# Attention kernel: six of 64 exponential units a body on VectorE instead of five, side work to GpSimd, a ring through all bodies

## The chip, the cores and the metric

The kernel runs on one NeuronCore of a Trainium2 chip. The metric is the time of one execution on the device in microseconds. All arithmetic is float32.

## The reference, cut to what matters

The program is a layer norm and a small gated network (phase a), an attention over 16 "wavelength" channels (phase b), and the same network again (phase c). The attention is what the change is about:

```python
Q, K, V = proj(Wq, bq), proj(Wk, bk), proj(Wv, bv)       # 32 batches, 256 tokens, 16 heads of 8
def wl_step(acc, wl):                                     # 16 channels
    cpm, iw = wl
    m = cpm[None, :, None, None]
    scores = jnp.einsum('bhqd,bhkd->bhqk', Q * m, K * m) * SCALE
    scores = scores * jnp.cos(KERR * scores * scores)
    attn = jax.nn.softmax(scores, axis=-1)
    return (acc + jnp.einsum('bhqk,bhkd->bhqd', attn, V) * iw, None)
acc, _ = jax.lax.scan(wl_step, acc0, (cos_pm, interference_weights))
return jnp.einsum('bse,ef->bsf', (acc / WL_CHANNELS) ..., Wo) + bo
```

The cosine is one for these inputs to within float32, which the kernel establishes at its start. The scores of a channel are then the plain scores times a number that depends on channel and head alone, so the raw scores are made once and exponentiated 16 times with another scale.

## The kernel before, in words

The attention works in 32 **bodies**. A body is one quad of four batches and one group of four heads; eight quads times four groups. Its 64 exponential **units** are one head and one channel each, a tile of 128x2048. They are taken in 32 **cells** of two channels of one head (16 cells for the pair of heads h=0, 16 for h=1). The engines have these parts:

- **ScalarE** (line 831) exponentiates the scaled scores `st` into a ring `ex` of four slots, one instruction a unit. Both units of a cell must be multiplied by the values before their slots are free.
- **VectorE** does one of the two units of five cells a body, those in `OFFLOADED = (6, 14, 18, 26, 30)`, into a fifth slot. A unit is six passes over 128x2048: I (scores to an integer that is the float's exponent and mantissa, L1017), M (mantissa mask, L1023), Q (L1027), W (L1031), E (exponent mask, L1035), e (L1038). `PASSES_IN` says in which cell each stands. M also waits until TensorE has read the unit before it.
- **TensorE** multiplies `ex` by the values (L916; for offloaded units also L924, the power times a constant), and between the cells does **bursts**: the projections k, q, v of the next body, its natural scores for the row maxima (nat), the turning of the maxima (peak), the scores themselves (st0 for h=0, st1 for h=1), and for the body before the turn and the output projection (wo). `AT` says in which cell each burst stands. A burst's two banks are emptied by VectorE in `evacuate`.
- **The fold** on VectorE: every second cell a bank of results is transposed into `turned` (L1050). After every fourth transpose come the reciprocals of the row sums (L1055), their product with the channels' weights (gain, L1059), and in the next cells `weight` (L1068) and `tree` (L1077 to L1088), which sums the channels.
- **VectorE** also copies the values of the next body over (`stage_v`, L1096 and L1099) and the output weights (`stage_wo`, L1091).
- **GpSimd** does nothing in the bodies; in phases a and c it copies and normalises (L534, L260).

The ring of four slots starts anew with each body: 59 units of ScalarE do not divide by four, so the table of turns is padded with one empty turn behind cell 30. The order on every engine is written out by hand from the tables, and the bodies run as body 0, a loop of five times six bodies, and the last body:

```python
TURNS = []
for _c in range(CELLS):
    TURNS += [_c] if _c in OFFLOADED else [_c, _c]
    if _c == OFFLOADED[-1]:
        TURNS += [None] * (len(OFFLOADED) % 4)
```

Ahead of the bodies stands a **prologue** that makes body 0's operands with nothing beside it: k, q, v, eight nat bursts, peak, four st bursts. Ahead of phase a a block of its own (`load_phase`) loads the inputs and computes the channel numbers; a barrier stands between it and the norm.

Of the kernel before, what the change touches and what calls it, by code (L numbers as in the profile page):

```python
# [73 lines left out]
def load_phase(nc, s, x_in, params_in, early_in):  # L74

    with ExitStack() as ctx:
# [12 lines left out]
        block = ctx.enter_context(nc.Block())  # L89
        x_tiles = x_in.rearrange("b (u p) f -> p (b u) f", p=P)  # L90

        @block.sync
        def _(sp):
# [7 lines left out]
        @block.vector  # L101
        def _(dve):
# [31 lines left out]
            for k in range(2):  # L134
# [19 lines left out]
                                    ALU.mult).then_inc(step, 1)  # L154
            dve.wait_ge(params_loaded, 16)
# [6 lines left out]
            dve.wait_ge(step, 19)  # L162

        @block.tensor
        def _(pe):
            pe.wait_ge(ones_set, 2)
            pe.wait_ge(squares_ready, 1)
            nc.tensor.matmul(psum[:, 0:2 * P], scratch[:, 0:P], scratch[:, P:3 * P], start=True,
                             stop=True).then_inc(sums_ready, 1)

        @block.scalar
        def _(act):
            act.wait_ge(angle_ready, 1)
            nc.scalar.activation(angle[:, 1, :], angle[:, 0, :], ACT.Sin).then_inc(sine_ready, 1)
            act.wait_ge(sine_ready, 1)
# [125 lines left out]
def norm_phase(nc, s, tag, normed, wait_load):  # L301

    with ExitStack() as ctx:
        psum = ctx.enter_context(nc.psum_tensor(f"ln_psum_{tag}", [P, 4, BANK], F32))
        norm = Norm(nc, ctx, s, tag, psum, 0, normed)
        block = ctx.enter_context(nc.Block())

        @block.vector
        def _(dve):
            for g in range(NORM_GROUPS + 1):  # L310
                if g < NORM_GROUPS:
                    if wait_load:
                        dve.wait_ge(s.x_loaded[g * s.x_chunks // NORM_GROUPS], 16)
                    norm.moments_of(dve, g)
                if g:
                    norm.scalars(dve, g - 1)

        @block.scalar
        def _(act):
            for g in range(NORM_GROUPS + 2):  # L320
# [14 lines left out]
        def _(pe):  # L335
            for g in range(NORM_GROUPS):
# [3 lines left out]
def ffn_phase(nc, s, tag, normed, out):  # L340
# [5 lines left out]
    with ExitStack() as ctx:  # L346
# [194 lines left out]
        def _(dve):  # L541
# [61 lines left out]
            for k in range(4):  # L603
                last_cycle(STEPS - 4 + k, k)
                if norm:
                    dve.wait_ge(x_ready, k + 1)
                    for g in (2 * k, 2 * k + 1):
                        norm.moments_of(dve, g)
                        if g:
                            norm.scalars(dve, g - 1)  # L610
            if norm:
                norm.scalars(dve, NORM_GROUPS - 1)
# [18 lines left out]

UNROLL = 6
# [6 lines left out]
OFFLOADED = (6, 14, 18, 26, 30)  # L639
PASSES_IN = (  # L640
    (("I", 0), ("M", 0), ("Q", 0),), (("W", 0),), (), (("E", 0), ("e", 0),),
    (("I", 1),), (), (), (("M", 1), ("Q", 1),),
    (("W", 1), ("E", 1),), (), (), (("e", 1),),
# [817 lines left out]
```

## Time and profile before

| | us |
|---|---|
| median of three runs | 3857.13 (3854.08 to 3861.48) |
| the profiled execution | 3858.6 |
| its span | 3856.8 |
| attention, first to last exponential | 243.0 to 3678.7 |
| ScalarE busy | 3606.8 (94%) |
| VectorE busy | 3523.4 (91%) |
| TensorE busy | 3193.0 (83%) |
| GpSimd busy | 114.0 (3%) |

The profile gives for each engine the busy time, for each line of the program the number and mean duration of its instructions, and what ended the idle time before them. The order of time comes from the timeline: start, length, engine, line, output and input of each instruction, equal neighbours merged, with the idle time ahead in brackets. The granted clock of TensorE is at its upper level (2.4 GHz) in the bodies.

### The profile page before, as it was taken

To read this page: it belongs to the slowest core of one execution; us is meant where nothing else is said; L and a number is where in the kernel's file an instruction comes from. 1 tells how busy PE (TensorE), PEld (TensorE's weight loads), DVE (VectorE), ACT (ScalarE), POOL (GpSimd) and SP (SyncE) were. 2 spreads that over 40 slices of the span, in tenths; PEclk is the share of its full clock that TensorE was granted. 3 is DMA by queue.
4 is the path that set the end of the run, shared out by engine and by line. 5 is a ranking of instruction groups with operands and counts; after the bars stand their busy time and mean duration, and the time that the engine had idled before them with its cause. 6 is when DMAs were issued, how large, how long until landed. Compare 5 with 4: busy or idle time off the path is not lost. (4 is left out here: it accounts for less than half of the span.)

```text
span 3856.8 us, 69766 instructions
## 1 busy us (share of the span) xinstructions
PE 3193.0 (83%) x26062; PEld 1249.5 (32%) x26062; DVE 3523.4 (91%) x3828; ACT 3606.8 (94%) x2272; POOL 114.0 (3%) x147
## 2 busy tenths in 40 slices
PE   6778888888888888888888888888888888888668
PEld 3443233333333333333333333333333332333234
DVE  4769999999999999999999999999999999999856
ACT  5559999999999999999999999999999999999955
POOL 2410000000000000000000000000000000000022
PEclk9879999999999999999999999999999999999979
DMA  2000000000000000000000000000000000000001
GB/s 55 1 22 1 8 8 8 8 8 8 9 8 8 1 8 8 9 9 8 8 8 8 8 2 8 8 8 8 8 8 9 8 8 1 8 8 1 1 1 44
DMA packets 26433, 36.28 MB, mean 9 GB/s; under 512 B 1248, under 2 KB 21728, under 8 KB 26080
## 3 DMA queue, kind: packets, MB, share of 16 engines
q1 hardware_dynamic: 26080, 31.56, 2.5%
q8 instruction: 223, 3.65, 0.4%
q14 instruction: 130, 1.06, 0.1%
HBM read 10.58 MB, written 4.19 MB: 4 GB/s over the span
## 5 line engine op out<-in xcount | busy, mean ns | idle before, releaser
L831 ACT ACTIVATE ex<-st 128x2048 f32<-128x2048 f32 x1888 | 3404.1, 1896 | 67.3 <-DVE st L987 35.7
L916 PE MATMUL att_psum<-ex,v_now 128*32 128x512 f32 x16384 | 1969.3, 600 | 546.9 <-ACT ex L831 526.5
L916 PEld LDWEIGHTS att_psum<-ex,v_now 128*32 128x32 f32 x16384 | 434.9, 109 | 1733.1 <-issue 983.8
L1050 DVE STREAM_TRANSPOSE turned<-att_psum 128x512 f32<-128x512 f32 x512 | 356.3, 705 | 21.6 <-issue 6.7
L987 DVE COPY st<-att_psum 128x1024 f32<-128x1024 f32 x256 | 304.1, 1218 | 16.9 <-PE att_psum L882 13.3
L975 DVE TENSOR_REDUCE peak<-att_psum 128x4 f32<-128x1024 f32 x256 | 306.8, 1219 | 10.4 <-PE att_psum L867 10.2
L867 PE MATMUL att_psum<-km,qs 32*128 32x256 f32 x2048 | 276.2, 399 | 0.5 <-DVE peak L975 0.5
L882 PE MATMUL att_psum<-qs,km 32*128 32x256 f32 x2048 | 273.9, 400 | 1.7 <-DVE qs L980 1.4
L882 PEld LDWEIGHTS att_psum<-qs,km 32*128 32x128 f32 x2048 | 190.3, 190 | 157.4 <-issue 90.6
L867 PEld LDWEIGHTS att_psum<-km,qs 32*128 32x128 f32 x2048 | 182.6, 187 | 174.6 <-issue 127.4
L1027 DVE SCALAR_TENSOR_TENSOR ex<-frac 128x2048 f32<-128x2048 f32 x96 | 220.1, 2292 | 3.3
L1038 DVE SCALAR_TENSOR_TENSOR ex<-ex,frac 128x2048 f32<-128x2048 f32 x96 | 220.0, 2292 | 3.3
L1031 DVE SCALAR_TENSOR_TENSOR frac<-frac,bits 128x2048 f32<-128x2048 f32 x96 | 219.7, 2288 | 2.2
L1023 DVE TENSOR_SCALAR frac<-bits 128x2048 uint32<-128x2048 uint32 x96 | 117.6, 1225 | 58.8 <-PE att_psum L924 57.7
L1068 DVE TENSOR_TENSOR turned<-turned,gain 128x1024 f32<-128x1024 f32 x128 | 156.4, 1222 | 2.2
L1077 DVE TENSOR_TENSOR turned<-turned 128x544 f32<-128x544 f32 (+1 forms) x256 | 148.7, 581 | 4.4
L1027 DVE SCALAR_TENSOR_TENSOR ex<-bits 128x2048 f32<-128x2048 f32 x64 | 146.7, 2292 | 2.2
L1038 DVE SCALAR_TENSOR_TENSOR ex<-ex,bits 128x2048 f32<-128x2048 f32 x64 | 146.4, 2288 | 1.1
L1031 DVE SCALAR_TENSOR_TENSOR bits<-bits,frac 128x2048 f32<-128x2048 f32 x64 | 145.3, 2271 | 1.1
L853 PE MATMUL att_psum<-rows,gp 128*128 128x512 f32 x256 | 128.7, 627 | 6.1 <-DMA rows<-ft 6.1
L1055 DVE RECIPROCAL sums<-turned 128x128 f32<-128x128 f32 x128 | 122.1, 954 | 4.4
L1017 DVE TENSOR_SCALAR bits<-st,chan_bits 128x2048 uint32<-128x2048 f32 x96 | 120.9, 1259 | 4.8 <-DVE ex L1038 4.6
(158 smaller groups left out, 2352.4 us busy)
## 6 DMA issues: line engine op xcount, KB each, us to landing
rows<-ft SPq DMA_DIRECT2D x32, 512.0 KB, 3.2
gp<-in_groups_dram SPq DMA_DIRECT2D x32, 163.0 KB, 2.2
x<-in_x_dram SPq DMA_DIRECT2D x8, 512.0 KB, 7.5
out_dram<-x SPq DMA_DIRECT2D x4, 1024.0 KB, 5.1
params<-in_params_dram SPq DMA_DIRECT2D x1, 632.0 KB, 6.7
early<-in_early_dram SPq DMA_DIRECT2D x1, 392.0 KB, 3.3
```

Of the source, the lines that this page charges most:

```text
L831: nc.scalar.activation(ex[:, turn % 4].rearrange("p b k q -> p (b k q)"), st[:, pair, c % HPP].rearrange("p b q -> p (b q)"), ACT.Exp, sca ...
L867: ins = nc.tensor.matmul(psum[:, slot + jj, qc * SEQ:(qc + 1) * SEQ], qs[strip, b, qc * P:(qc + 1) * P], km[strip, b, :], start=(qc == 0), ...
L882: ins = nc.tensor.matmul(psum[:, slot + jj, kc * SEQ:(kc + 1) * SEQ], km[strip, b, kc * P:(kc + 1) * P], qs[strip, b, :], start=(kc == 0), ...
L916: ins = nc.tensor.matmul(psum[STRIP * b:STRIP * (b + 1), bank, :], v_now[:, b, kc, h * HPP + jj, :], ex[:, slots[0]:slots[1] + 1:slots[1] ...
L975: ins = nc.vector.tensor_reduce(to, banks.rearrange("p j (c q) -> p j c q", c=2), AX.X, ALU.max, negate=True)
L987: ins = nc.vector.tensor_copy(st[:, h, :, b, :], banks)
L1027: nc.vector.scalar_tensor_tensor(out=e, in0=m, scalar=QM, in1=m, op0=ALU.add, op1=ALU.mult).then_inc(pass_done, 1)
L1031: nc.vector.scalar_tensor_tensor(out=m, in0=m, scalar=QW, in1=power, op0=ALU.add, op1=ALU.mult).then_inc(pass_done, 1)
L1038: nc.vector.scalar_tensor_tensor(out=e, in0=e, scalar=QQ, in1=m, op0=ALU.add, op1=ALU.mult).then_inc(vec_exp_done, 1)
L1050: nc.vector.transpose(turned[:, 2 * (g % 4):2 * (g % 4) + 2].rearrange("p w c s -> p (w c s)"), psum[:, PV + g % 4, :]).then_inc(pv_used, 1)
L1068: nc.vector.tensor_tensor(both, both, gain[:].rearrange("p w c (j o) -> p (w c) j o", o=1) .to_broadcast([P, 64, HPP, HD]), ALU.mult).then ...
L1077: nc.vector.tensor_tensor(flat[:, 0:n8, 0:HPP * V1 - 1], flat[:, 0:n8, 0:HPP * V1 - 1], flat[:, n8:2 * n8, 0:HPP * V1 - 1], ALU.add).then_ ...
```

## The change

1. `OFFLOADED` has six cells, (4, 10, 14, 20, 26, 30), so ScalarE does 58 units a body and VectorE six. `PASSES_IN` and `AT` are rewritten to match.
2. The pass I of each unit goes to GpSimd, ahead of it a small `mark` that carries the waits. It may start when the scores are there and VectorE has ended the unit before. M waits for it on a new semaphore `int_done`.
3. The gain and `weight` of the fold go to GpSimd, in the cell of the reciprocals; `tree` stays on VectorE two cells later.
4. `stage_v` and `stage_wo` go to GpSimd (as products with a constant and a copy). VectorE's write of the next values now waits until they are copied.
5. The ring no longer starts anew: 4 x 58 turns divide by four, so the slot of a turn depends on the body's place among four (`phase`). The loop runs six times over four bodies; four are written out on either side.
6. The prologue makes only what pair h=0 needs (four nat, peak for half of the partitions, four st, then v). The other four nat and two small peaks (`natx`, `peakx`) move into body 0, cells 0 to 2.
7. The load block is merged into the norm of phase a, with no barrier between. In the last cycles of phase a's network VectorE does the scalars of a pair of norm groups one step later.

```diff
-OFFLOADED = (6, 14, 18, 26, 30)
+OFFLOADED = (4, 10, 14, 20, 26, 30)
...
+TURNS = [c for c in range(CELLS) for _ in range(1 if c in OFFLOADED else 2)]
+assert GROUPS * len(TURNS) % 4 == 0
...
+def slot_of(turn, phase):
...
+    return (phase * len(TURNS) + turn) % 4
...
-AT = (("st1", (1, 1, 2, 3)), ("k", (4,)), ("q", (5,)), ("turn", (7,)), ("v", (8,)), ("wo", (9,)),
-      ("nat", (10, 11, 12, 12, 16, 17, 20, 20)), ("peak", (22,)), ("st0", (24, 24, 28, 28)))
+AT = (("st1", (1, 1, 2, 3)), ("k", (3,)), ("q", (6,)), ("turn", (7,)), ("v", (8,)), ("wo", (9,)),
+      ("nat", (12, 13, 15, 16, 17, 19, 20, 23)), ("peak", (24,)), ("st0", (25, 25, 26, 28)))
...
-PROLOGUE = ([("k", 0), ("q", 0), ("v", 0)] + [("nat", (n // BPQ, n % BPQ)) for n in range(PAIRS * BPQ)] +
-            [("peak", 0)] + [("st", (0, b)) for b in range(BPQ)])
+PROLOGUE = ([("k", 0), ("q", 0)] + [("nat", (0, b)) for b in range(BPQ)] + [("peak", 0)] +
+            [("st", (0, b)) for b in range(BPQ)] + [("v", 0)])
...
+                def to_integer(i, order, first, last, phase):
...
+                    if not zero(unit):
+                        pool.wait_ge(vec_exp_done, unit)
+                        pool.wait_ge(int_done, unit * 2)
+                    nc.gpsimd.tensor_tensor(mark[:], one[:], one[:], ALU.mult).then_inc(int_done, 1)
+                    k = phase * (HPG * WL) + (h * HPP + c % HPP) * WL + w
+                    nc.gpsimd.tensor_scalar(whole[:], st[:, h, c % HPP].rearrange("p b q -> p (b q)"), s.chan_bits[:, k:k + 1],
+                                            float(EXP_TOP), ALU.mult, ALU.add).then_inc(int_done, 1)
...
+                    pool.wait_ge(sums_ready, i * 4 + (half + 1))
...
+                    nc.gpsimd.tensor_tensor(both, both, gain[:].rearrange("p w c (j o) -> p (w c) j o", o=1)
+                                            .to_broadcast([P, 64, HPP, HD]), ALU.mult).then_inc(fold_step, 1)
...
-                    if name == "I":
...
+                    if name == "M":
+                        dve.wait_ge(int_done, unit * 2 + 2)
```

The order of the instructions shows what this moves at three places. First VectorE in the middle of a body of the kernel before, from the reciprocals of a fold's quarter:

```order
L1055 RECIPROCAL sums<-turned 128x128 [waits pv_used]
L1057 REGISTER_ALU
L1059 TENSOR_TENSOR gain<-sums,iw 128x128 [waits z_ready]
L951 REGISTER_ALU
L975 TENSOR_REDUCE peak<-att_psum 128x2x2 [waits work_ready]
L1068 TENSOR_TENSOR turned<-turned,gain 128x64x2x8 [waits fold_step]
L1037 REGISTER_ALU
L1038 SCALAR_TENSOR_TENSOR ex<-ex,bits 128x2048 [waits pass_done]
```

The gain and the weighting are VectorE's own and stand between its other work. Then VectorE at the same quarter of the fold in the changed kernel (cells 10 and 11), up to the first step of the tree:

```order
L1160 RECIPROCAL sums<-turned 128x128 [waits pv_used]
L1124 ISA
L1127 REGISTER_ALU [waits vec_exp_done,int_done]
L1128 TENSOR_SCALAR frac<-bits 128x2048 [waits cell_done]
L1131 ISA
L1132 SCALAR_TENSOR_TENSOR ex<-frac 128x2048 [waits pass_done]
L1135 REGISTER_ALU
L1136 SCALAR_TENSOR_TENSOR frac<-frac,bits 128x2048 [waits pass_done]
L1139 REGISTER_ALU
L1140 TENSOR_SCALAR bits<-bits 128x2048 [waits pass_done]
L1142 REGISTER_ALU
L1143 SCALAR_TENSOR_TENSOR ex<-ex,frac 128x2048 [waits pass_done]
```

Gain and weighting are gone, and right behind the reciprocals come the five passes of a unit in one piece; the integer pass is no longer among them. Last, GpSimd over the same cells of the changed kernel, where the kernel before has nothing:

```order
L843 TENSOR_TENSOR mark<-one 128x1 [waits int_done]
L845 TENSOR_SCALAR bits<-st,chan_bits 128x2048
L854 ISA
L856 TENSOR_TENSOR gain<-sums,iw 128x128 [waits z_ready]
L859 ISA
L860 TENSOR_TENSOR turned<-turned,gain 128x64x2x8 [waits fold_step]
L878 REGISTER_ALU
L832 TENSOR_TENSOR wo_now<-params,one 33x128 [waits work_used]
```

The integer pass for the unit in cell 14 stands behind them, so it is queued behind the weighting.

## Rows read from the trace of the kernel before

**Rows 1.** The page: busy us, share of the span, instructions of each engine.
```profile
PE 3193.0 (83%) x26062; PEld 1249.5 (32%) x26062; DVE 3523.4 (91%) x3828; ACT 3606.8 (94%) x2272; POOL 114.0 (3%) x147
```
**Rows 2.** Timeline of ScalarE in the bodies: start, length, instruction, count, [idle before].
```profile
243.00 7.31 ACT L831 ACTIVATE ex<-st 128x2048 f32<-128x2048 f32 x4 [35.71 <-DVE st L987]
...
561.76 106.34 ACT L831 ACTIVATE ex<-st 128x2048 f32<-128x2048 f32 x59 [0.64 <-PE att_psum L916]
668.74 106.34 ACT L831 ACTIVATE ex<-st 128x2048 f32<-128x2048 f32 x59 [0.64 <-PE att_psum L916]
...
1008.56 91.93 ACT L831 ACTIVATE ex<-st 128x2048 f32<-128x2048 f32 x51 [3.73 <-PE att_psum L916]
...
3674.95 3.71 ACT L831 ACTIVATE ex<-st 128x2048 f32<-128x2048 f32 x2 [0.56 <-PE att_psum L916]
```
**Rows 3.** One body by engine: stretch, busy us (instructions) of PE, PEld, DVE, ACT, POOL.
```profile
3461.00:3568.00 107.00, 90.65 (x780) 34.22 (x776) 103.51 (x101) 106.35 (x59) 0.00 (x0) 1.00 0.00 1
```
**Rows 4.** Groups by line, whole trace: count, busy us, mean ns, idle before.
```profile
L1027 DVE SCALAR_TENSOR_TENSOR ex<-frac 128x2048 f32<-128x2048 f32 x96 | 220.1, 2292 | 3.3
L1031 DVE SCALAR_TENSOR_TENSOR frac<-frac,bits 128x2048 f32<-128x2048 f32 x96 | 219.7, 2288 | 2.2
L1068 DVE TENSOR_TENSOR turned<-turned,gain 128x1024 f32<-128x1024 f32 x128 | 156.4, 1222 | 2.2
L1017 DVE TENSOR_SCALAR bits<-st,chan_bits 128x2048 uint32<-128x2048 f32 x96 | 120.9, 1259 | 4.8 <-DVE ex L1038 4.6
L1023 DVE TENSOR_SCALAR frac<-bits 128x2048 uint32<-128x2048 uint32 x96 | 117.6, 1225 | 58.8 <-PE att_psum L924 57.7
L924 PE MATMUL att_psum<-bits,v_const 128*32 128x256 f32 x1536 | 100.8, 379 | 0.0
L1059 DVE TENSOR_TENSOR gain<-sums,iw 128x128 f32<-128x128 f32 x128 | 37.4, 292 | 4.4
L1096 DVE COPY v_now<-v_next 128x512 f32<-128x512 f32 x64 | 25.7, 402 | 0.0
L1099 DVE TENSOR_SCALAR v_const<-v_next 128x256 f32<-128x256 f32 x64 | 18.2, 285 | 0.0
```
**Rows 5.** Timeline of VectorE in one body: the wait of M.
```profile
2229.49 1.23 DVE L1023 TENSOR_SCALAR frac<-bits 128x2048 uint32<-128x2048 uint32 x1 [1.51 <-PE att_psum L924]
```
**Rows 6.** Timeline of phases a and c: GpSimd alone and beside VectorE.
```profile
20.68 2.23 POOL L260 TENSOR_SCALAR normed_a<-x,ln_rstd_a,ln_shift_a 128x128 f32<-128x128 f32 x5 [20.23 <-DVE ln_shift_a L236]
...
77.00 1.89 POOL L534 COPY normed_a<-fresh_a  x1 [35.35 <-DVE fresh_a L574]
...
113.94 2.29 DVE L588 SCALAR_TENSOR_TENSOR x<-fresh_a,x  x1
...
114.16 3.83 POOL L534 COPY normed_a<-fresh_a  x1 [7.74 <-DVE fresh_a L574]
...
166.89 0.23 DVE L553 SCALAR_TENSOR_TENSOR coef_a<-th_a,ffn_consts,gc_base_a 128x16 f32<-128x16 f32 x1
167.16 2.29 DVE L559 TENSOR_TENSOR prod_a<-normed_a,coef_a 128x2048 f32<-128x2048 f32 x1
...
167.04 2.57 POOL L260 TENSOR_SCALAR ln_normed_a_next<-x,ln_rstd_a_next,ln_shift_a_next 128x128 f32<-128x128 f32 x1 [20.16 <-DVE ln_shift_a_next L236]
...
3822.73 3.83 POOL L534 COPY normed_c<-fresh_c  x1 [5.87 <-DVE fresh_c L574]
...
3826.29 0.30 DVE L553 SCALAR_TENSOR_TENSOR coef_c<-th_c,ffn_consts,gc_base_c 128x16 f32<-128x16 f32 x1 [1.48 <-ACT th_c L495]
```
**Rows 7.** Timeline of VectorE outside the bodies: start of the norm, of the scalars, the nat evacuations.
```profile
15.82 1.65 DVE L219 BATCH_NORM_STATS2 ln_stats_a<-x 128x6 f32<-128x128 f32 x8 [6.07 <-PEq L76]
...
166.53 0.20 DVE L234 RECIPROCAL ln_rstd_a_next<-ln_std_a_next 128x8 f32<-128x8 f32 x1 [10.33 <-ACT ln_std_a_next L227]
...
218.10 3.69 DVE L975 TENSOR_REDUCE peak<-att_psum 128x4 f32<-128x1024 f32 x3 [0.51 <-PE att_psum L867]
...
229.46 1.23 DVE L975 TENSOR_REDUCE peak<-att_psum 128x4 f32<-128x1024 f32 x1 [0.48 <-PE att_psum L867]
```

More of the change, by code:

```diff
@@ L71, with __init__ @@
     pass
[L74 to L76 removed]
+class Load:
+    def __init__(self, nc, ctx, s, x_in, params_in, early_in):
         def sem(name):
@@ L690, in plan_of @@
                 plan[c].append(("st", (1, n)))
+            elif kind == "natx":
+                plan[c].append((kind, (1, n)))
+            elif kind == "peakx":
+                plan[c].append((kind, n))
             elif kind == "st0" and not last:
@@ new lines, in _, with body @@
+                pool.wait_ge(zeros_set, 5 + HPG)
+                for h in range(PAIRS):
+                    stage_v(h, PROLOGUE.index(("v", 0)) + 1)
+                def body(i, first, last, phase):
+                    n0 = bursts_before(i)
+                    for c in range(CELLS):
+                        if c == 5 and not first:
+                            pool.wait_ge(cell_done, i * CELLS)
+                            stage_v(1, n0)
+                        if c == 21 and not last:
+                            pool.wait_ge(cell_done, i * CELLS + PAIR_CELLS)
+                            stage_v(0, n0 + (place("v", 0, first, last) + 1))
+                        if c == 11:
+                            if not first:
+                                pool.wait_ge(work_used, n0 + (place("wo", 0, first, last) + 1))
+                            stage_wo(phase)
+                        if c == 2 and not first:
+                            weight(i - 1, 3)
+                        elif c % 8 == 2 and c > 2:
+                            weight(i, c // 8 - 1)
+                        for name, order in PASSES_IN[c]:
+                            if name == "I":
+                                to_integer(i, order, first, last, phase)
@@ L788, in _ @@
+                body_loop(pool, body)
+                weight(BODIES - 1, 3)
         @block.sync
@@ L930, in _, with body @@
                     burst(kind, k, n, 2 * (n % 2), -1, False, False)
-                def body(i, first, last):
+                def body(i, first, last, phase):
                     n0, u = bursts_before(i), 0
@@ L1106, in _, with body @@
                     evacuate(kind, k, n, 2 * (n % 2), -1, False, False)
-                for h in range(PAIRS):
-                    stage_v(h, PROLOGUE.index(("v", 0)) + 1)
-                def body(i, first, last):
+                def body(i, first, last, phase):
                     n0, u = bursts_before(i), 0
```

245 lines of the change are left out of this document (122 added, 123 removed), and 7 rows, old and new, of the table PASSES_IN.

## The prediction

> **What bounds the kernel now.** I read the page's busy table first [rows 1]: ScalarE 94%, VectorE 91%, TensorE 83% of the span, GpSimd 3%. These are averages over three phases, so next the timeline of ScalarE in the bodies [rows 2]. It shows the frame of everything: from the first exponential at 243.00 us to the end of the last at 3678.66 us are 3435.7 us, or 107.36 us for each of 32 bodies. In a usual body ScalarE works 106.34 us on 59 units without a hole, waits 0.64 us for TensorE where the ring starts anew, and goes on; body to body that is 668.74 - 561.76 = 106.98 us. A unit takes 106.34/59 = 1.802 us. What is missing to 107.36 are a few longer waits such as the 3.73 us at 1008.56. So ScalarE sets the pace of the bodies. One body by engine [rows 3] shows who is near behind: of 107.00 us VectorE is busy 103.51, TensorE 90.65. VectorE has 3.5 us a body over, and 1.51 of these are one wait of pass M for TensorE [rows 5]; the other 2.0 are small gaps between its 101 instructions, which stay. VectorE thus needs 103.5 + 2.0 = 105.5 us a body. A unit can't be moved to it as it stands: the change must first take work off it.
>
> **ScalarE's part.** 58 units instead of 59 and no restart of the ring: 58 x 1.802 = 104.5 us a body, 2.9 us less than 107.36. That is the floor of the changed body, and it is the whole prize: 32 x 2.86 = 91 us.
>
> **VectorE's part.** Removed from a body, by the mean durations of [rows 4]: five passes I, 5 x 1.26 = 6.3 us; four weightings, 4 x 1.22 = 4.9; four gains, 4 x 0.29 = 1.2; the copies of values, 2 x (0.40 + 0.29) = 1.4. Sum 13.8 us. Added: passes M, Q, W, E, e of a sixth unit. M is 1.23, Q 2.29, W 2.29 [rows 4]; E is the same kind of mask as M and e the same form as Q, so 2 x 1.23 + 3 x 2.29 = 9.3 us. The net is -4.5 us, so VectorE needs 105.5 - 4.5 = 101.0 us against a floor of 104.5: 3.5 us a body are over if nothing new makes it wait. TensorE gets the products of one more unit, 100.8/96 = 1.05 us [rows 4], on top of 90.65; it stays at 88% and its bursts still fit between cells.
>
> **GpSimd's part.** It did nothing here; now it has 25 instructions a body: six integer passes with their marks, four gains, four weightings, four value copies, one copy of weights. The trace has no integer pass on it. A copy of 128x2048 took 1.89 us, five tensor_scalars of 128x128 took 2.23 us, 0.45 each [rows 6]. By the first an integer pass costs 1.9 us, by the second 16 x 0.45 = 7.2. Most of the 0.45 is the start of an instruction, as the copy proves by its sixteenfold size at four times the price, so I take 2.0 and 0.3 for the mark. The weighting has two inputs over 1024 elements: 0.95 us by the copy, 3.6 by eight small ones; I take the middle, 2.2. The Trainium skill (GPSIMD Engine Reference, section 3.1, Elementwise) gives 4497 ns for a two-input add of 2048 elements, so 2.25 us for half of them; the sum would not move. All of it: 6 x 2.3 + 4 x (2.2 + 0.4) + 4 x 0.7 + 0.3 = 27 us a body, a quarter of its time. As a load that is nothing. What matters is where its results are waited for, and what it does to VectorE's access to SBUF.
>
> **Where a result comes late.** In the kernel before, VectorE weights between its other instructions and reads the result when it likes. In the changed order of cells 10 and 11 it goes from the reciprocals straight into M, Q, W, E, e, 9.3 us in one piece, and behind it waits one reduce (1.2 us) and then the tree. The rows say how GpSimd fares beside such a piece [rows 6]: the copy that takes 1.89 us alone took 3.83 when it met a scalar_tensor_tensor of VectorE (from 113.94 us), and a 0.45 us instruction took 2.57 beside the product of 167.16. VectorE's product still took its 2.29 us. So I expect the weighting to end only 2 to 3 us behind the piece, and the tree to wait 1.5 us for it. The same happens at two more places: in cell 21 (values and the integer pass of unit 4 are queued behind the second weighting, M waits) and in cell 5 (the integer pass of unit 1 is queued behind the weighting of the body before). That is 3 x 1.5 = 4.5 us. At the other two units that start behind st or x evacuations, 3 to 5 us that read PSUM, the pass is hidden whole. VectorE's own loss I take from the only row in which it came upon a running copy: 0.30 us (at 3826.29) for an instruction that takes 0.23 (at 166.89) [rows 6], so 0.07; with three such meetings a body 0.2 us. Bounds: nothing is late (0), or each of the eleven large instructions costs its own length (14, a rival below). I take 4.7 us. Of this 3.5 are covered by what VectorE has over; 1.2 come on top of the floor. **Body: 104.5 + 1.2 = 105.7 us.**
>
> **Outside the bodies** [rows 7]. Load merged: the norm starts at 15.82 us after 6.07 us of idle time for a barrier; the idle time goes, -6 (bounds -4 and -6; what is late next is the first part of x). Scalars one step later: VectorE sat 10.33 us before 166.53 waiting for ScalarE's root; it can do a last cycle in that time, but GpSimd, which normalises behind it, starts no earlier; I take -7 (0 and -10). Prologue: the eight nat evacuations last from 218.10 to 230.69, 12.6 us; four of them go and v moves behind, -7. Body 0 pays some back, since the values and the first integer pass then run on GpSimd before M may start (about 5 us) and natx stands before st1: I take -5 for both (+3 and -8). Sum -18 us (-7 and -24).
>
> **The sum**, against the profiled execution's 3858.6 us: 3858.6 - 18 + 32 x (105.7 - 107.36) = 3858.6 - 18 - 53 = 3787.5. This execution lies 1.5 us over the median of the three runs, so the forecast is 3786 us.
>
> **Rivals.** (1) All hidden. The late results fit in VectorE's 3.5 us, ScalarE is never held: 3858.6 - 18 - 91 = 3749. For it: before the change ScalarE kept its pace in spite of VectorE at 97%. Against: the new plan leaves M of unit 2 to the start of TensorE's cell 14 about one unit's passes, so a wait there reaches TensorE at once.
> (2) VectorE is held by GpSimd: the slower side. If an instruction of GpSimd that has been let in keeps VectorE out for its whole length, each one that stands ready at a gap between two dependent passes costs that length. At the three quarters of the fold that run into passes: 3 x (2.2 + 0.3); integer passes that reach into a tree: 3 x 1.8; values 1. That is 14 us, VectorE needs 101 + 14 = 115 us a body and is the bound: 3840.6 + 32 x 7.7 = 4087 us. It decides from 6.9 us a body on, for 101.0 + 6.9 = 107.9 is the body at which the 18 us outside are eaten up. For it: GpSimd's own delays in [rows 6] are as long as VectorE's instruction, so access is given whole, not shared. Against: VectorE's own loss there is 0.07 us, though that instruction came 0.27 us before the copy's end (3822.73 + 3.83). The Trainium skill (SBUF, State Buffer, Who interferes with whom) says that of the two the one that starts second is fully blocked, and counts two-input VectorE instructions among those that meet GpSimd's reads. By that rule the changed kernel is slower, at this rival's 4087 or somewhat under; the trace agrees for GpSimd's side and has no row for the other with a long instruction.
> (3) A mix: VectorE loses some 8 us a body, 109 us, 3893 us.
> (4) The change does not do what it says: the ring still waits. It would show as 0.6 us holes in ScalarE's row and cost 32 x 0.6 = 20 us on (1); it lies inside the range.
>
> **Chances.** Forecast, some late results (3765 to 3850): 0.38. All hidden (3742 to 3765): 0.24. About even, within 7.7 us, which is the 0.2% that a measurement of this kernel can tell from no change: 0.05. Slower by (3) or (2), 3865 to 4090: 0.33. Since both signs have weight, the likeliest case alone has 3765 to 3850. The range must leave out no more than two in ten: from 3745, the hidden case, to 3990, which takes in (3) and the lower half of (2).
>
> **What would show it.** ScalarE's row should read 58 units in 104.5 us and go on with no wait at the start of a body. Right or wrong by step: the integer pass on GpSimd near 2.0 us when alone and under 4.5 beside VectorE; the weighting near 2.2; the tree's first step with an idle time of 1 to 2 us ahead of it, released by GpSimd; passes Q, W, e still at 2.29 us. If those means rise to 2.5 us or more, or VectorE is busy near 100% of a body while ScalarE waits for TensorE several times in it, rival (2) is what happens. If ScalarE has no waits, it is (1). The norm should start near 9.7 us and the first exponential some 18 us before 243. The forecast is wrong above all if GpSimd's instructions are longer than taken, for they stand in one queue: at 4 us an integer pass that queue delays M in most cells.

## The result, and the profile after

| | before | after |
|---|---|---|
| median, us | 3859.31 (3854.08 to 3861.51, 4 runs) | 4024.88 (4020.81 to 4027.30, 4 runs) |
| ratio | | 1.0434 (95%: 1.0417 to 1.0452) |
| span of the profiled execution | 3856.8 | 4024.0 |

The changed kernel is 166 us slower. The forecast was 3786 us and missed both the size and the sign: the time lies above its range, and rival (2), VectorE held by GpSimd, is what happened. In this and every later section a ratio is to the kernel before, measured again beside that run (its medians lie between 3858.7 and 3861.6 us). The page's busy table of the kernel after, beside [rows 1]:

```profile
PE 3342.1 (83%) x26582; PEld 1312.6 (33%) x26582; DVE 3732.6 (93%) x3414; ACT 3567.2 (89%) x2239; POOL 1359.9 (34%) x949
```

VectorE executes 414 instructions fewer than before and is busy 209 us longer. ScalarE's work fell as planned and its share fell to 89%: it waits. Its timeline after, as in [rows 2] (start, length, instruction, count, idle time before):

```profile
223.44 7.31 ACT L932 ACTIVATE ex<-st 128x2048 f32<-128x2048 f32 x4 [28.16 <-DVE st L1102]
...
562.87 1.91 ACT L932 ACTIVATE ex<-st 128x2048 f32<-128x2048 f32 x1 [1.61 <-DVE st L1102]
566.13 52.45 ACT L932 ACTIVATE ex<-st 128x2048 f32<-128x2048 f32 x29 [1.35 <-PE att_psum L1031]
620.95 1.91 ACT L932 ACTIVATE ex<-st 128x2048 f32<-128x2048 f32 x1 [2.37 <-PE att_psum L1031]
...
675.17 1.92 ACT L932 ACTIVATE ex<-st 128x2048 f32<-128x2048 f32 x1 [1.70 <-DVE st L1102]
```

The first exponential starts 19.6 us earlier than in [rows 2]. The wait for `st` comes once a body, at 562.87 and 675.17, so a body takes 112.3 us there; from the first exponential to the end of the last, at 3843.31, it is 3619.9/32 = 113.1 us against 107.36. That is 32 x 5.76 = 184 us lost in the bodies, less the 19.6 won ahead of them: 165 of the 167 us between the two spans. One body by engine, as in [rows 3]:

```profile
1000.00:1113.00 113.00, 96.51 (x800) 36.26 (x796) 110.79 (x88) 105.32 (x59) 39.60 (x25) 0.95 0.02 7
```

VectorE is busy 110.79 of 113.00 us and is now the bound. GpSimd is busy 39.6 us instead of the 27 forecast, and the granted clock reads 0.95 instead of 1.00. Which of VectorE's instructions grew, the groups by line show. Of before, those that [rows 4] doesn't have:

```profile
L1038 DVE SCALAR_TENSOR_TENSOR ex<-ex,bits 128x2048 f32<-128x2048 f32 x64 | 146.4, 2288 | 1.1
L1077 DVE TENSOR_TENSOR turned<-turned 128x544 f32<-128x544 f32 x128 | 91.7, 717 | 0.1
L1083 DVE TENSOR_TENSOR att<-turned 128x128 f32<-128x128 f32 x64 | 18.7, 293 | 2.2
```

The same work after, and GpSimd's groups:

```profile
L1143 DVE SCALAR_TENSOR_TENSOR ex<-ex,bits 128x2048 f32<-128x2048 f32 x96 | 273.3, 2846 | 2.2
L1136 DVE SCALAR_TENSOR_TENSOR bits<-bits,frac 128x2048 f32<-128x2048 f32 x96 | 269.8, 2810 | 1.1
L1132 DVE SCALAR_TENSOR_TENSOR ex<-frac 128x2048 f32<-128x2048 f32 x96 | 264.9, 2759 | 2.2
L1143 DVE SCALAR_TENSOR_TENSOR ex<-ex,frac 128x2048 f32<-128x2048 f32 x96 | 222.4, 2316 | 3.3
L1168 DVE TENSOR_TENSOR turned<-turned 128x544 f32<-128x544 f32 x128 | 198.2, 1549 | 3.4 <-POOL turned L860 3.4
L1174 DVE TENSOR_TENSOR att<-turned 128x128 f32<-128x128 f32 x64 | 68.9, 1076 | 2.2
L860 POOL TENSOR_TENSOR turned<-turned,gain 128x1024 f32<-128x1024 f32 x128 | 429.8, 3357 | 10.0
L845 POOL TENSOR_SCALAR bits<-st,chan_bits 128x2048 uint32<-128x2048 f32 x96 | 197.6, 2058 | 0.0
```

Three of the six forms of the two-input passes rose by about half a microsecond each, and the tree's first sum doubled. By body: passes 3 x (0.56 + 0.52 + 0.47) = 4.6 us, first sums 4 x (1.549 - 0.717) = 3.3, quarter results 2 x (1.076 - 0.293) = 1.6; with the rest of the tree and the masks 10.5 us that no row of before had. That a mean rose by 0.5 us hides how: single instructions do not grow by 0.5. The timeline of VectorE and GpSimd after, at two meetings:

```profile
1057.04 1.33 DVE L1128 TENSOR_SCALAR frac<-bits 128x2048 uint32<-128x2048 uint32 x1 [0.23 <-PE att_psum L1031]
1057.37 2.89 POOL L860 TENSOR_TENSOR turned<-turned,gain 128x1024 f32<-128x1024 f32 x1
1058.41 4.00 DVE L1132 SCALAR_TENSOR_TENSOR ex<-frac 128x2048 f32<-128x2048 f32 x1
...
1068.74 1.97 POOL L845 TENSOR_SCALAR frac<-st,chan_bits 128x2048 uint32<-128x2048 f32 x1
1069.46 2.30 DVE L1168 TENSOR_TENSOR turned<-turned 128x544 f32<-128x544 f32 x2
```

At the first the weighting stands ready behind the mask. The mask ends at 1058.37, the weighting is let in and ends at 1060.26; pass Q, whose start is recorded at 1058.41, ends at 1062.41, which is 2.15 us behind the weighting's end, about one whole pass. So Q did not run slower; it could go on only when GpSimd had ended. The mask ahead of it had kept the weighting out in turn: 2.89 us for what takes 2.03 undisturbed (experiment 10). At the second the integer pass is already running, and the two tree sums that take 0.717 + 0.445 = 1.16 us take 2.30.

### The profile page after: what moved, and what is told of

Same layout as the page of the kernel before. It is cut to its first block and busy times, and to the rows that moved or that the text cites. A ratio compares the mean times of both kernels' runs of the same rounds, so it can differ in the third digit from the quotient of the medians.

```text
span 4024.0 us, 68878 instructions
## 1 busy us (share of the span) xinstructions
PE 3342.1 (83%) x26582; PEld 1312.6 (33%) x26582; DVE 3732.6 (93%) x3414; ACT 3567.2 (89%) x2239; POOL 1359.9 (34%) x949
## 5 line engine op out<-in xcount | busy, mean ns | idle before, releaser
L1023 PE MATMUL att_psum<-ex,v_now 128*32 128x512 f32 x16384 | 2063.4, 623 | 521.1 <-ACT ex L932 285.5
L843 POOL TENSOR_TENSOR mark<-one 128x1 f32<-128x1 f32 x192 | 46.5, 242 | 1386.6 <-DVE ex L1143 1014.3
L856 POOL TENSOR_TENSOR gain<-sums,iw 128x128 f32<-128x128 f32 x128 | 167.6, 1309 | 976.6 <-DVE sums L1160 976.6
L860 POOL TENSOR_TENSOR turned<-turned,gain 128x1024 f32<-128x1024 f32 x128 | 429.8, 3357 | 10.0
L1143 DVE SCALAR_TENSOR_TENSOR ex<-ex,bits 128x2048 f32<-128x2048 f32 x96 | 273.3, 2846 | 2.2
L1168 DVE TENSOR_TENSOR turned<-turned 128x544 f32<-128x544 f32 (+1 forms) x256 | 266.0, 1039 | 7.8 <-POOL turned L860 3.4
L1136 DVE SCALAR_TENSOR_TENSOR bits<-bits,frac 128x2048 f32<-128x2048 f32 x96 | 269.8, 2810 | 1.1
L1132 DVE SCALAR_TENSOR_TENSOR ex<-bits 128x2048 f32<-128x2048 f32 x96 | 221.2, 2304 | 2.2
L845 POOL TENSOR_SCALAR bits<-st,chan_bits 128x2048 uint32<-128x2048 f32 x96 | 197.6, 2058 | 0.0
L845 POOL TENSOR_SCALAR frac<-st,chan_bits 128x2048 uint32<-128x2048 f32 x96 | 190.2, 1981 | 0.0
```

Of the source, the lines that this page charges most:

```text
L845: nc.gpsimd.tensor_scalar(whole[:], st[:, h, c % HPP].rearrange("p b q -> p (b q)"), s.chan_bits[:, k:k + 1], float(EXP_TOP), ALU.mult, AL ...
L860: nc.gpsimd.tensor_tensor(both, both, gain[:].rearrange("p w c (j o) -> p (w c) j o", o=1) .to_broadcast([P, 64, HPP, HD]), ALU.mult).then ...
L1023: ins = nc.tensor.matmul(psum[STRIP * b:STRIP * (b + 1), bank, :], v_now[:, b, kc, h * HPP + jj, :], ex[:, slots[0]:slots[1] + 1:slots[1] ...
L1132: nc.vector.scalar_tensor_tensor(out=e, in0=m, scalar=QM, in1=m, op0=ALU.add, op1=ALU.mult).then_inc(pass_done, 1)
L1136: nc.vector.scalar_tensor_tensor(out=m, in0=m, scalar=QW, in1=power, op0=ALU.add, op1=ALU.mult).then_inc(pass_done, 1)
L1143: nc.vector.scalar_tensor_tensor(out=e, in0=e, scalar=QQ, in1=m, op0=ALU.add, op1=ALU.mult).then_inc(vec_exp_done, 1)
```

## The experiments

Theory A: a two-input instruction of VectorE on SBUF and a reading one of GpSimd exclude each other, each for its whole length, and VectorE's dependent passes leave a gap in which a waiting GpSimd gets in. Rival B: GpSimd itself costs nothing; the loss is in the new plan of cells, in late results, or in six units being too many.

**1 and 2. GpSimd's work alone, in the kernel before.** Products of GpSimd in a tile of their own, that nobody waits for, are released when pass Q of each unit begins:

```diff
+                for order in range(len(OFFLOADED)):
+                    unit = i * len(OFFLOADED) + order
+                    pool.wait_ge(spare_done, unit + 1)
+                    pool.wait_ge(pass_done, unit * (PASS_COUNT - 1) + 2)
+                    nc.gpsimd.tensor_tensor(spare[:], spare[:], spare[:], ALU.mult).then_inc(spare_done, 1)
```

In the second kernel the product has one element and a memset of 128x1530, which reads nothing, follows it.

> The kernel before, unchanged in its own work (five units, all on VectorE), plus 160 two-input products of 128x1024 on GpSimd, one beside the pass Q of every unit, on a tile that nobody else reads and whose result nobody waits for. Theory A (GpSimd, once let in, keeps a VectorE instruction that needs the shared side of SBUF out for its whole length): the pass behind Q, W, goes from 2.29 to about 4.0 us in each of the 160 units; VectorE needs 105.5 + 5 x 1.7 = 114 us a body and the time is near 3859 + 32 x 6.7 = 4070 us. Theory B (VectorE has the right of way, the loss in the changed kernel came from results that are late): W stays at 2.29 us, since nobody waits for this result, and the time stays at 3859 us.

> As the run with the products, but GpSimd's instruction beside Q is a memset of 128x1530, about 1.4 us, behind a product of one element: it only writes. If what keeps VectorE out is any long instruction of GpSimd, W is longer by up to 1.4 us and the time near 3859 + 32 x 5 = 4020 us. If it is reading that collides, all passes stay at 2.29 us and the time at 3859 us, within 10.

Measured: with the product 4031.3 us, ratio 1.0439 (1.0409 to 1.0470); with the memset 3860.5 us, ratio 0.9997 (0.9986 to 1.0008). 160 products of 2 us that no one needs slow the kernel as much as the whole change under study. The expectation of theory A, 4070 us with W at 4.0 us every time, was too high: W is 3.87 us where the whole product is left to run and 3.34 in the mean. The timeline of VectorE in the kernel with the product:

```profile
2012.67 2.29 DVE L1038 SCALAR_TENSOR_TENSOR ex<-bits 128x2048 f32<-128x2048 f32 x1
2015.00 3.87 DVE L1042 SCALAR_TENSOR_TENSOR bits<-bits,frac 128x2048 f32<-128x2048 f32 x1
...
2051.23 2.29 DVE L1038 SCALAR_TENSOR_TENSOR ex<-frac 128x2048 f32<-128x2048 f32 x1
2054.72 2.36 DVE L998 COPY st<-att_psum 128x1024 f32<-128x1024 f32 x2 [1.20 <-PE att_psum L893]
2056.99 2.28 DVE L1042 SCALAR_TENSOR_TENSOR frac<-frac,bits 128x2048 f32<-128x2048 f32 x1
```

and of GpSimd:

```profile
2012.72 4.00 POOL L795 TENSOR_TENSOR spare<-spare 128x1024 f32<-128x1024 f32 x1 [19.03 <-DVE bits L1034]
...
2051.28 4.00 POOL L795 TENSOR_TENSOR spare<-spare 128x1024 f32<-128x1024 f32 x1 [14.51 <-DVE frac L1034]
```

The product starts 0.05 us behind Q, is kept out for the whole of Q, and works until 2016.72; W ends at 2018.87, again 2.15 us behind it. Q itself keeps its 2.29 us: who is first isn't touched. The second meeting shows another case: behind Q stands a copy from PSUM. It begins 0.56 us before the product ends and keeps its length (2.36 us for two), and W, behind it, meets no product and takes 2.28. So the next instruction isn't held whatever it is. Experiment 10 shows the same with the whole length of a weighting.

The memset is a true counterpart, because it too is running when W begins:

```profile
2017.68 2.30 POOL L795 TENSOR_TENSOR spare<-spare 128x1 f32<-128x1 f32 x1 [21.20 <-DVE frac L1035]
2019.92 1.37 POOL L796 MEMSET spare<- 128x1530 f32 x1
2019.96 2.29 DVE L1043 SCALAR_TENSOR_TENSOR frac<-frac,bits 128x2048 f32<-128x2048 f32 x1
```

It starts 0.04 us ahead of W, runs 1.37 us beside it, and W keeps 2.29 us. So a long instruction of GpSimd does not hold VectorE by its length alone; the one that reads does.

**3. The same product, half as long** (128x512).

> The kernel before with a product of GpSimd, in a tile of its own that nobody waits for, released as pass Q of each of the five units begins, as in the run with 128x1024, but of 128x512, half as long. There W rose from 2.29 to 3.34 us in the mean (3.87 where it was hit: 1.58 of a product of 2.03) and the kernel by 170 us. If VectorE is held as long as the product works, W falls to 2.29 + (1.02 - 0.45) = 2.86 where it is hit, about 2.67 in the mean, and the kernel to about 3920 us (3865 to 3925). If a meeting has a fixed price, W stays near 3.3 and the kernel near 4030. If it costs nothing below some length, 3860.

Measured: 3994.0 us, ratio 1.0341 (1.0320 to 1.0363).

```profile
1998.27 2.29 DVE L1038 SCALAR_TENSOR_TENSOR ex<-bits 128x2048 f32<-128x2048 f32 x1
2000.60 3.01 DVE L1042 SCALAR_TENSOR_TENSOR bits<-bits,frac 128x2048 f32<-128x2048 f32 x1
```

A hit W took 3.01 us, 0.86 less than with the product of twice the length: the price of a meeting goes by length, as A says, and a fixed price is refuted for the pass. The kernel's time however missed A's 3920 us (range to 3925) and lies nearer to the 4030 that stood for a fixed price: VectorE lost some 2.2 us a body (3 x 0.48 + 2 x 0.36, by the means 2768 and 2634 ns of L1042), the body grew by 4.2. In this run VectorE waited 87 us in all for the score burst ahead of L998, against 13 before, and the mean granted clock was 0.953 against 0.979. I read this as a pass that is late making TensorE late, and TensorE making VectorE wait in turn; how the 2.2 us become 4.2 is not shown, and it stays open.

**4. The weighting on a quarter of its blocks**, in the changed kernel, the rest of the code as it is. It leaves three quarters of the numbers unweighted:

```diff
-                    nc.gpsimd.tensor_tensor(both, both, gain[:].rearrange("p w c (j o) -> p (w c) j o", o=1)
-                                            .to_broadcast([P, 64, HPP, HD]), ALU.mult).then_inc(fold_step, 1)
+                    nc.gpsimd.tensor_tensor(both[:, 0:16], both[:, 0:16],
+                                            gain[:].rearrange("p w c (j o) -> p (w c) j o", o=1)[:, 0:16]
+                                            .to_broadcast([P, 16, HPP, HD]), ALU.mult).then_inc(fold_step, 1)
```

> The changed kernel, with GpSimd's weighting on 16 of the 64 blocks only (three quarters of the numbers are left unweighted). Theory A: what VectorE loses follows the length of the instruction: the passes that now take 4.00 us take about 2.7, the body shrinks by 3 to 4 x 1.3 = 4 to 5 us, the time is near 4025 - 32 x 4.5 = 3880 us. Theory B (a result that is late by a fixed queue) would give less than half of that, over 3950 us.

Measured: 3822.5 us, ratio 0.9899 (0.9870 to 0.9927), 202 us less than the changed kernel, and below both expectations (3880 by A, over 3950 by B). Passes that were 4.00 us are 2.61 to 2.62, the tree's first sum is 1235 ns instead of 1549, and VectorE is busy 174 us less (3558.9 against 3732.6). The other 28 us are idle time of VectorE that went with it. A's sum had reckoned with the passes alone. The plan of cells, six units, the integer passes and every wait are those of the changed kernel, so rival B's "the plan" falls; its late results fall too, for in the changed kernel VectorE waits under 4 us in all for GpSimd. What is long in the weighting is what holds the program.

**5 to 7. Taking parts back.** The changed kernel with GpSimd's integer passes and fold given back to VectorE, both, or one of them. The core of the two edits (the lines around them that carry the waits, and the cell of `weight`, one later than on GpSimd, are left out):

```diff
-                        elif c % 8 == 2 and c > 2:
-                            weight(i, c // 8 - 1)
...
+                        elif c % 8 == 3 and c > 3:
+                            weight(i, c // 8 - 1)
...
-                            if name == "I":
-                                to_integer(i, order, first, last, phase)
...
+                            exp_pass(name, i, order, first, last, phase)
```

> The changed kernel with the integer passes and the gain and weighting back on VectorE (six units, ring through bodies, copies of values still on GpSimd). VectorE then needs 101.0 + 7.6 + 6.1 = 114.7 us a body and must be the bound with no help from GpSimd: near 4025 + 32 x 1.7 = 4080 us. If it comes out under 4025, GpSimd's help cost VectorE more than it took off; if the copies of values and of the output weights still collide, add up to 2 us a body (4140).

> The changed kernel with gain and weighting back on VectorE; integer passes and copies stay on GpSimd. Taken off VectorE are then 7.6 us of integer passes and 1.4 of copies; given back 6.1 us of weighting; the three passes at 4.00 us go back to 2.29 (3 x 1.7 us) and the gains no longer collide. VectorE needs 101.0 + 6.1 + 10.5 - 7 = 110.6 us: about 3950 us. If the weighting on GpSimd was worth its price, this would be over 4025.

> The changed kernel with its six integer passes back on VectorE and the fold (gain, weighting) and the copies of values still on GpSimd: the fourth corner of a square whose other three are the changed kernel (4025 us), the fold back (3980) and both back (4116). Taking the fold to GpSimd costs 45 us there while the integer passes are on GpSimd. If that cost is VectorE being held by the weighting and nothing else, it is there with the integer passes on VectorE too: 4116 + 45, so 4150 to 4180 us, and passes Q, W, e still show means near 2.8 us. If the cost comes only from GpSimd's queue (an integer pass late behind a weighting), the fold is now a gain of its 6.1 us a body: 4116 - 195 = 3920 us.

| integer pass on | fold on | us | ratio (95%) |
|---|---|---|---|
| GpSimd | GpSimd (the change) | 4024.9 | 1.0434 (1.0417 to 1.0452) |
| GpSimd | VectorE | 3979.7 | 1.0305 (1.0279 to 1.0330) |
| VectorE | GpSimd | 4088.6 | 1.0590 (1.0574 to 1.0606) |
| VectorE | VectorE | 4116.4 | 1.0660 (1.0627 to 1.0693) |

Six units can't be done on VectorE alone, as the prediction's sum said. With both back 4080 us were expected and 4140 if the copies of values still collide; with the fold back about 3950: measured are 4116 and 3980. Moving six integer passes, 6 x 1.26 = 7.6 us a body, gains 137 us with the fold on VectorE, of the 242 that they are worth. Moving the fold, 6.1 us a body and so 195 us, loses 45 us in one row and gains only 28 in the other. The last run was expected at 4150 to 4180 us if the 45 us were all in the weighting's meetings with passes, and at 3920 if they came from GpSimd's queue alone; it gave 4089, and both missed. Its groups show that the meetings are there without any integer pass on GpSimd:

```profile
L1139 DVE SCALAR_TENSOR_TENSOR ex<-ex,bits 128x2048 f32<-128x2048 f32 x96 | 273.2, 2846 | 2.2
L1132 DVE SCALAR_TENSOR_TENSOR frac<-frac,bits 128x2048 f32<-128x2048 f32 x96 | 272.1, 2834 | 1.1
L1164 DVE TENSOR_TENSOR turned<-turned 128x544 f32<-128x544 f32 x128 | 94.3, 737 | 3.4 <-POOL turned L847 3.4
```

and that the tree is free again, 737 ns against 1549. The kernel with the fold back on VectorE shows what the integer passes do alone:

```profile
L1152 DVE TENSOR_TENSOR turned<-turned,gain 128x1024 f32<-128x1024 f32 x128 | 191.8, 1499 | 2.2
L1161 DVE TENSOR_TENSOR turned<-turned 128x544 f32<-128x544 f32 x128 | 135.1, 1055 | 1.1
```

The tree's first sum takes 1055 ns there, and the weighting, now VectorE's, 1499 instead of 1222, which is 35 us in all that the expected 3950 us had left out. So the two parts share the damage: the weighting holds the passes, the integer pass holds the tree, and the weighting where that is VectorE's. Together they cost more than one by one: adding the two single steps gives 4162 us for the third row, 73 more than the measured 4089. Most of it is the tree's first sum, which costs 198.2 us in the changed kernel and 135.1 and 94.3 with one part taken back, 92.1 with both: 61 us more than additive. That the integer pass meets the tree more often when it is queued behind a weighting is my reading of this.

One more victim shows in the last kernel, at a mask, an instruction with one input. First VectorE's row, then GpSimd's:

```profile
2754.63 3.08 DVE L1124 TENSOR_SCALAR bits<-frac 128x2048 uint32<-128x2048 uint32 x1 [0.60 <-PE att_psum L1016]
2754.59 2.03 POOL L847 TENSOR_TENSOR turned<-turned,gain 128x1024 f32<-128x1024 f32 x1
```

A mask takes 1.23 us alone; with the weighting running 0.04 us ahead of it it takes 3.08. So theory A's "two-input" is too narrow: the masks are held too. The reciprocals, one input as well, are not: they keep 954 ns in both kernels, though 31 of the changed kernel's begin with an integer pass running.

**8 and 9. What the rest of the change is worth.** The kernel before with the ring through bodies alone, and a kernel with five units on VectorE, the tables of before, the ring, and the change's prologue, load block and scalars:

```diff
-OFFLOADED = (4, 10, 14, 20, 26, 30)
+OFFLOADED = (6, 14, 18, 26, 30)
```

> The kernel before with the ring through bodies alone (and the loop of four bodies that it needs). If the 0.64 us wait at each body's start is only the ring's restart: 3860 - 32 x 0.64 = 3840 us. If the wait just moves to another place of the body because VectorE, at 97%, is as late as ScalarE: 3860 us.

> The kernel before in all that its bodies do (five units, all work on VectorE, the tables of before), with the change's ring through bodies, its prologue, its merged load and its later scalars. Ring: 0.64 us a body, 20 us. Outside the bodies: the changed kernel's first exponential came 19.6 us earlier, of which its body 0 gives back a part. Both: 3860 - 20 - 15 = 3825 us, range 3815 to 3845.

Measured: the ring alone 3831.9 us, ratio 0.9921 (0.9899 to 0.9943), 8 us better than expected; all but the sixth unit and GpSimd's side work 3815.3 us, ratio 0.9880 (0.9860 to 0.9900), at the lower edge of its range. With five units ScalarE runs 453 units without a hole:

```profile
699.17 815.74 ACT L862 ACTIVATE ex<-st 128x2048 f32<-128x2048 f32 x453
```

The 16.6 us between the two are what load, scalars and prologue bring.

**10. The same change with GpSimd's work moved in time.** If A holds, the work on GpSimd needs no less of it, only another place: beside VectorE's reads of PSUM. The long instructions of GpSimd wait for the pass ahead of such a read, and integer passes for the end of a tree; bursts q and the last nat move to cells 5 and 21, and one tree behind a burst, so that a read of PSUM stands there. The first added wait below is in `weight` and stands for the last pass e, the last one for the end of a tree:

```diff
-      ("nat", (12, 13, 15, 16, 17, 19, 20, 23)), ("peak", (24,)), ("st0", (25, 25, 26, 28)))
+      ("nat", (12, 13, 15, 16, 17, 19, 20, 21)), ("peak", (24,)), ("st0", (25, 25, 26, 28)))
...
+                    pool.wait_ge(vec_exp_done, units)
...
+                        weight(i - 1, 3, n6 + 1)
+                        pool.wait_ge(folded, i * 4)
+                    to_integer(i, 1, first, last, phase)
```

> The changed kernel with the same work on the same engines, but each long GpSimd instruction is let go only where VectorE reads PSUM next: the weighting behind the last pass of a unit (in front of two row-maxima evacuations), the integer passes of units 0, 1, 3 and 4 behind the fold's tree, the copies of values behind Q of unit 1 and behind the integer pass of unit 5; two bursts and one tree are moved a cell or two to make room. Theory A (whole length, only against VectorE's instructions that read SBUF twice or in two streams): the 4.00 us passes go back to 2.3, VectorE loses 2 to 3 us a body instead of 10.5, and since it then needs 103 to 104 us ScalarE sets the pace again: 104.5 to 106 us a body, 3780 to 3830 us. Theory B (a loss by load, wherever GpSimd works) leaves it near 4000 us.

Measured: 3814.3 us, ratio 0.9875 (0.9856 to 0.9894): 211 us less than the changed kernel, with the same instructions on the same engines. Its groups:

```profile
L861 POOL TENSOR_TENSOR turned<-turned,gain 128x1024 f32<-128x1024 f32 x128 | 259.6, 2028 | 784.3 <-DVE ex L1152 784.1
L1177 DVE TENSOR_TENSOR turned<-turned 128x544 f32<-128x544 f32 x128 | 92.5, 723 | 43.3 <-POOL turned L861 43.3
```

The weighting takes 2.03 us, the tree's sum 0.72, and the six forms of the passes 2.26 to 2.32. The tree now waits for the weighting, 43.3/128 = 0.34 us on the mean: the wait that the prediction feared is there, and cheap. A weighting beside two reads of PSUM looks like this (VectorE, then GpSimd):

```profile
1876.34 2.35 DVE L1093 TENSOR_REDUCE peak<-att_psum 128x4 f32<-128x1024 f32 x2
1876.59 2.02 POOL L861 TENSOR_TENSOR turned<-turned,gain 128x1024 f32<-128x1024 f32 x1 [10.33 <-DVE ex L1152]
```

Neither is longer than alone. Since waits, bursts and one tree were moved at once, the kernel's time doesn't say which of the moves gave what; the passes back at 2.29 us are the evidence. One meeting doesn't fit the theory:

```profile
1962.58 1.17 DVE L1114 COPY att_t<-att_psum 32x1024 f32<-32x1024 f32 x1
1962.68 3.75 POOL L827 COPY v_now<-v_next 128x512 f32<-128x512 f32 x1
1963.69 2.26 DVE L1145 SCALAR_TENSOR_TENSOR bits<-bits,frac 128x2048 f32<-128x2048 f32 x1
```

GpSimd's copy of 0.61 us begins beside a read of PSUM and a whole microsecond ahead of pass W, and yet it is the copy that is kept out, until W has ended. Why stays open.

What holds this kernel is one wait of ScalarE a body:

```profile
467.32 104.55 ACT L941 ACTIVATE ex<-st 128x2048 f32<-128x2048 f32 x58 [1.35 <-PE att_psum L1032]
```

**11 and 12. The last wait.** It is for TensorE's products of cell 5, behind a unit of VectorE that ends late and behind burst q. One kernel moves the burst, the other the unit:

```diff
-AT = (("st1", (1, 1, 2, 3)), ("k", (3,)), ("q", (5,)), ("turn", (7,)), ("v", (8,)), ("wo", (9,)),
+AT = (("st1", (1, 1, 2, 3)), ("k", (3,)), ("q", (6,)), ("turn", (7,)), ("v", (8,)), ("wo", (9,)),
```
```diff
-OFFLOADED = (4, 10, 14, 20, 26, 30)
+OFFLOADED = (5, 10, 14, 20, 26, 30)
```

> The version with six units and GpSimd's work beside VectorE's reads of PSUM (3814 us), with the burst q in cell 6 instead of 5. There ScalarE waits 1.35 to 1.70 us once a body for TensorE's products of cell 5, which stand behind burst q (1.98 us). With q behind them the wait should go: body 104.6 us, 3814 - 32 x 1.3 = 3772 us (3768 to 3785). VectorE loses q's evacuation as cover of the second integer pass (pass M 1.2 us later), within its 4.5 us. Rival: that wait only moves to the next late unit, or VectorE's new loss reaches TensorE: 3805 to 3830.

> The same version with the first unit of VectorE in cell 5 instead of cell 4 (burst q in cell 5). TensorE waited 0.8 us for that unit's last pass ahead of the products that ScalarE then waited for. If the unit's late end is what holds ScalarE, it has 3.6 us more and the wait goes: 3772 us (3768 to 3790), as with q moved. If the burst is the cause and not the unit, ScalarE still waits about 1 us: 3800 to 3820. Its price: pass M of the second unit must wait for TensorE's products of cell 5, some 2 us of VectorE's 4.5.

Measured: burst moved 3797.6 us, ratio 0.9839 (0.9826 to 0.9852); unit moved **3767.3 us, ratio 0.9762 (0.9749 to 0.9776)**, the fastest of all. With the burst moved ScalarE still waits 0.7 to 0.9 us in most bodies and over 2 us in some, and the time lies between the expected 3772 us and the 3805 of its rival: moving the burst alone gives 17 us, moving the unit alone 47, so the late unit is the main cause. With the unit moved the expected 3772 is met within 5 us:

```profile
1925.99 194.87 ACT L941 ACTIVATE ex<-st 128x2048 f32<-128x2048 f32 x108 [0.64 <-PE att_psum L1032]
...
2000.00:2104.60 104.60, 91.23 (x796) 34.76 (x788) 100.03 (x87) 104.47 (x59) 32.03 (x25) 1.00 0.02 8
```

The first row is of the timeline, the second one body by engine. ScalarE goes 108 units without a hole, 1.804 us each, and such a body is the 104.5 us that the prediction named as its floor; the mean of the 32 is 105.1.

## Why the prediction was wrong, point by point

- **What bounds the kernel before: right.** Taking ScalarE's holes away with nothing else (the ring alone) gave 28 us: its waits between exponentials fell from 31.4 us in all, of which 32 x 0.64 = 20 are the regular holes, to 10.4.
- **ScalarE's part: right.** The floor 58 x 1.802 = 104.5 us is reached in most bodies of experiment 12.
- **VectorE's part without interference: right in size.** Foreseen were 101.0 us with 2.0 us of gaps, so 99.0 busy; experiment 12 has 100.0.
- **GpSimd's own durations: right.** Integer pass 1.97 us alone (2.0 taken), mark 0.19 (0.3), weighting 2.03 (2.2), gain 0.40 (0.4), `v_now` 0.61 and `v_const` 0.61 (0.7 for one copy). The forecast sum was 27 us a body, and these durations add up to 25.5. GpSimd shows as busy 32.0 us in experiment 12, since most of the gains (1.31 us in the mean) and half of the `v_now` copies (3.7) begin beside passes and are kept out, and 39.6 in the changed kernel.
- **Late results: wrong in kind.** 4.5 us were taken for VectorE's waits for GpSimd. After the change the tree waits 3.4 us for the weighting in the whole trace, and M 0.2 us for the integer pass. The weighting is never late, because it doesn't stand behind the piece of five passes as the prediction had it; it gets in at the first gap between two of them, or between a mask and a pass.
- **VectorE's own loss: this is the step that failed.** The prediction took 0.07 us a meeting and 0.2 a body from the one row at 3826.29 [rows 6]; it is 10.5 us a body, 4.6 in the three passes that meet a weighting and nearly all of the rest in the trees. The row was no evidence: it met only the last 0.27 us of a copy, with an instruction of 128x16. The rows beside it had shown that a GpSimd instruction is kept out whole by VectorE's, and the symmetric case was left to a rival with a third of the chance.
- **Rival (2): right in mechanism and place, a third too high.** It had 14 us of loss where 10.5 were measured, three quarters of the fold at 2.5 us and three integer passes in a tree at 1.8. Measured are three passes at 4.00 instead of 2.29, 1.7 each, since not all of the weighting's 2.03 us falls on the pass. The forecast for it was 4087 us, with a body of 115 us; the body is 113.1. Its turning point, 6.9 us a body, is passed. The Trainium skill (SBUF — State Buffer, Who interferes with whom) states the exclusive lock between a two-input VectorE instruction and a reading GpSimd one, and that an instruction of GpSimd that only writes is no party to it. Experiments 1 and 2 agree: 2.29 to 3.87 us beside a product, and 2.29 beside the memset.
- **Outside the bodies: right.** -18 us were foreseen; measured are -19.6 at the first exponential, 12.0 of them ahead of the prologue (VectorE's first evacuation in it at 201.32 instead of 213.36 us; 13 foreseen for load and scalars) and 7.5 in it (7 foreseen), and 16.6 us between experiments 8 and 9. The bounds written behind the sum are not those of its terms: -4, 0 and +3 add up to -1, not to -7.
- **TensorE: missing from the sum.** It was kept at 88% with room; the prediction didn't ask what a late pass does to it (below). Its instructions are busy 3342.1 us in the changed kernel and 3210.4 in experiment 12, with the same number of them.
- **Rival (1), all hidden, 3749 us:** what experiment 12 comes near to, at 3767, once GpSimd's work stands beside reads of PSUM.

## What to carry to other kernels

GpSimd's time isn't free beside a VectorE that runs two-input passes, or masks like these, over SBUF: count every GpSimd instruction that reads at its whole length, on VectorE, wherever a gap between dependent passes lets it in. Here the same work cost next to nothing when a wait held it back until VectorE read PSUM; with a few bursts and one tree moved to make room, that turned 1.043 into 0.988 with no instruction moved to another engine. And where a trace shows a conflict from one side only, price the other side by the length of the instruction, not by the one small row that happens to exist.

## What the runs showed that was not expected

**TensorE's clock falls behind its waits.** In the bodies of the changed kernel the granted clock is 0.95, in those of before 1.00. The timeline of TensorE after, at two waits, and these stretches by engine (the granted clock is the third number from the right):

```profile
1068.54 3.38 PE L1023 MATMUL att_psum<-ex,v_now 128*32 128x512 f32 x16 [3.46 <-ACT ex L932]
...
1073.78 1.92 PE L1023 MATMUL att_psum<-ex,v_now 128*32 128x512 f32 x16
...
1091.22 2.92 PE L1023 MATMUL att_psum<-ex,v_now 128*32 128x512 f32 x16 [1.50 <-DVE ex L1143]
```
```profile
1068.00:1072.00 4.00, 3.46 (x24) 0.98 (x28) 3.93 (x5) 2.30 (x2) 2.14 (x2) 0.57 0.00 0
1090.00:1095.00 5.00, 3.78 (x28) 1.43 (x32) 4.96 (x5) 3.87 (x3) 4.21 (x4) 0.70 0.01 2
```

Sixteen products that take 1.92 us at the upper level of 2.4 GHz take 3.38 us when TensorE has waited 3.46 us ahead of them, near the lower level of 1.2 GHz. At the second wait, which is for a pass of VectorE that took 4.00 us, they take 2.92. The length of the one wait doesn't settle it: in the bodies of the kernel before TensorE also waits 1.50 us again and again, with the clock at 1.00 behind it; but none of its waits there reaches 3 us, and in the changed kernel one or two a body do. So a pass that ends late can cost TensorE more than the delay, and ScalarE behind it. In experiment 12 the clock in the body is 1.00 again. How much of the 166 us is the clock and how much the delay itself was not separated.

**A tiny instruction is held as long as a large one.** In the second experiment the product of one element takes 2.30 us (at 2017.68), since it is issued 0.05 us behind the start of pass Q and kept out for all of it; the `mark` of the changed kernel, of the same size, takes 0.19 us alone. GpSimd's busy time is therefore partly waiting: its 39.6 us a body in the changed kernel hold 25.5 of work.
